# The gate's mix product on GpSimd, the head sums in two pieces, and a new order of all stages

## The diff under test

One of the five mix products, the gate's (`mu3a`, `mu3b`), is no longer made by VectorE: ScalarE copies the bank into `mx`, and GpSimd multiplies by `delta` there and then adds `x`. The head sums run in two pieces of two quarters each, with one semaphore step per piece; those that wait for them count in halves. The whole `SCHEDULE` is in a new order, with other stage offsets, and so the PSUM banks are dealt out anew. `dv_mus` has eight parts instead of ten (6 and 7 are gone).

```diff
 SCHEDULE = [
...
+    ("dv_h2", 0, -44), ("act_store", 0, -55), ("pe_pv", 1, -15), ("gp_kv", 2, -58), ("sp_zg", 0, -21), ("dv_mus", 5, -42),
+    ("act_c", 0, -53), ("pe_yT", 0, -17), ("dv_scan", 8, -43), ("dv_scan", 9, -43), ("act_d", 0, -53), ("pe_yT", 1, -17),
+    ("gp_add", 0, -57), ("sp_spread", 12, -22), ("dv_scan", 10, -43), ("act_sq", 0, -54), ("pe_red", 0, -16),
+    ("dv_prod", 1, -43), ("gp_kv", 3, -58), ("act_th", 0, -53), ("dv_h2", 1, -44), ("pe_ffn", 0, -17),
+    ("sp_spread", 13, -22), ("dv_prod", 2, -43), ("act_zr", 0, -52), ("pe_ffn", 1, -17), ("dv_scan", 11, -43),
+    ("gp_gate", 0, -59), ("act_c", 1, -53), ("dv_mus", 8, -42), ("pe_z", 0, -14), ("sp_spread", 14, -22),
+    ("dv_scan", 12, -43), ("act_c", 2, -53), ("pe_fT", 0, -17), ("dv_mus", 9, -42), ("gp_add", 1, -57), ("act_rg", 0, -54),
+    ("dv_prod", 3, -43), ("sp_spread", 15, -22), ("pe_fT", 1, -17), ("dv_scan", 13, -43), ("act_th", 1, -53),
+    ("gp_kv", 4, -58), ("dv_scan", 14, -43), ("pe_red", 1, -16), ("act_y", 0, -54), ("dv_yl", 0, -44),
...
 ]
```

```diff
             def shift_difference(n, _):
...
+                wait(pool, p_mul, n.times(1))
                 pool.wait_ge(p_col, n.times(1, 1))
...
             def mix_add(n, a):
                 emptied(pool, n, f"mu{a}b")
                 m = mx[:, (1 + a) % MXRING, :, :]
+                if MIXES[a] == MIX_G:
+                    nc.gpsimd.tensor_tensor(m, m, delta[:, :, :], ALU.mult).then_inc(p_mul, 1)
+                    pool.wait_ge(p_mul, n.times(1, 1))
                 nc.gpsimd.tensor_tensor(m, m, xT[:, n.off % 2, :, 1:TB + 1], ALU.add).then_inc(p_add, 1)
...
             def carry(j, m):
...
-                act.wait_ge(pe_red, j.times(VT, m + 1 - VT))
+                act.wait_ge(pe_red, j.times(2, m // 2 - 1))
...
+            def gate_mix(n, i):
+
+                if i == 0:
+                    filled(act, n, "pw")
+                take(n, f"mu3{'ab'[i]}", mx[:, (1 + 3) % MXRING, 2 * i:2 * i + 2, :], lambda w: w[:, :].rearrange("p (f t) -> p f t", f=2))
...
-                    if a >= 2:
-                        filled(dve, n, ("pw", "pw", "pk")[a - 2])
+                    if a == 2 or a == 4:
+                        filled(dve, n, "pw" if a == 2 else "pk")
...
-            def reduce_heads(j, m):
-
-                if m % 2 == 0:
-
-                    wait(pe, v_ob, j.times(2, m // 2 - 1))
-                pe.wait_ge(v_p, j.times(PAIRS, VG // 2 * (m + 1)))
-                for hh in range(HH):
-                    for vi in range(VG):
-                        ins = nc.tensor.matmul(O[m // 2][NH * vi:NH * vi + NH, (m % 2) * TB:(m % 2) * TB + TB],
-                                               head_sel[:, hh, 0, :], state[:, VG * m + vi, hh, 0:TB],
-                                               start=(hh == 0), stop=(hh == HH - 1), tile_position=(0, NH * vi))
+            def reduce_heads(j, i):
+
+                wait(pe, v_ob, j.times(2, i - 1))
+                pe.wait_ge(v_p, j.times(PAIRS, VG * (i + 1)))
+                for m in (2 * i, 2 * i + 1):
+                    for hh in range(HH):
+                        for vi in range(VG):
+                            ins = nc.tensor.matmul(O[i][NH * vi:NH * vi + NH, (m % 2) * TB:(m % 2) * TB + TB],
+                                                   head_sel[:, hh, 0, :], state[:, VG * m + vi, hh, 0:TB],
+                                                   start=(hh == 0), stop=(hh == HH - 1), tile_position=(0, NH * vi))
                 ins.then_inc(pe_red, 1)
```

More of the change, by code:

```diff
@@ new lines @@
+    ("dv_scan", 12, -43), ("act_c", 2, -53), ("pe_fT", 0, -17), ("dv_mus", 9, -42), ("gp_add", 1, -57), ("act_rg", 0, -54),
+    ("dv_prod", 3, -43), ("sp_spread", 15, -22), ("pe_fT", 1, -17), ("dv_scan", 13, -43), ("act_th", 1, -53),
+    ("gp_kv", 4, -58), ("dv_scan", 14, -43), ("pe_red", 1, -16), ("act_y", 0, -54), ("dv_yl", 0, -44),
+    ("sp_spread", 0, -21), ("pe_pg", 0, -15), ("dv_yl", 1, -44), ("act_c", 3, -53), ("gp_kv", 5, -58), ("dv_scan", 15, -43),
+    ("pe_zr", 0, -14), ("act_zr", 1, -52), ("dv_prod", 4, -43), ("sp_spread", 1, -21), ("pe_var", 0, -16),
@@ new lines @@
+    ("gp_add", 2, -57), ("act_t2", 0, -52), ("dv_prod", 5, -43), ("dv_prod", 6, -43), ("pe_pg", 1, -15),
+    ("act_agT", 0, -51), ("dv_prod", 7, -43), ("sp_spread", 2, -21), ("gp_kv", 6, -58), ("pe_mus", 0, -14),
+    ("act_ew", 0, -52), ("dv_out", 0, -44), ("dv_out", 1, -44), ("pe_proj", 4, -15), ("act_s1", 0, -51), ("dv_zl", 0, -41),
+    ("gp_add", 3, -57), ("sp_spread", 3, -21), ("act_n1", 0, -51), ("pe_zr", 1, -14), ("dv_ob", 0, -43), ("dv_ob", 1, -43),
+    ("act_mu", 0, -52), ("pe_proj", 0, -14), ("gp_kv", 7, -58), ("sp_spread", 4, -21), ("dv_scan", 0, -42),
@@ new lines @@
+    ("act_k", 0, -52), ("pe_agT", 0, -13), ("dv_scan", 1, -42), ("dv_gate", 0, -42), ("act_mu", 1, -52),
+    ("gp_delta", 0, -56), ("pe_mus", 1, -14), ("sp_spread", 5, -21), ("dv_scan", 2, -42), ("act_xT", 0, -51),
+    ("pe_w2", 0, -14), ("dv_scan", 3, -42), ("gp_add", 4, -57), ("act_xT", 1, -51), ("dv_mus", 0, -41), ("pe_lora", 0, -13),
+    ("sp_spread", 6, -21), ("dv_mus", 1, -41), ("act_s2", 0, -54), ("pe_wo", 0, -16), ("dv_on", 0, -43),
+    ("gp_mix0", 0, -56), ("act_n2", 0, -54), ("dv_gate", 1, -42), ("pe_mus", 2, -14), ("sp_spread", 7, -21),
@@ new lines @@
+    ("dv_scan", 4, -42), ("act_v", 0, -52), ("gp_bonus", 0, -58), ("dv_ruk", 0, -42), ("pe_proj", 1, -14),
+    ("act_v", 1, -52), ("dv_scan", 5, -42), ("sp_spread", 8, -21), ("pe_mus", 3, -14), ("dv_mus", 2, -41),
+    ("act_yT", 0, -54), ("gp_kv", 0, -57), ("dv_agl", 0, -40), ("pe_wo", 1, -16), ("act_yT", 1, -54), ("dv_mus", 3, -41),
+    ("sp_spread", 9, -21), ("pe_xT", 0, -13), ("dv_zg", 0, -41), ("act_bs", 0, -53), ("gp_kv", 1, -57), ("dv_prod", 0, -42),
+    ("pe_xT", 1, -13), ("act_mx0", 0, -51), ("dv_lora", 0, -40), ("sp_spread", 10, -21), ("gp_sq", 0, -58),
@@ L75 @@
+    ("pe_bs", 0, -15), ("act_f", 0, -54), ("dv_lora", 1, -40), ("dv_scan", 6, -42), ("pe_mus", 4, -14), ("act_f", 1, -54),
+    ("dv_scan", 7, -42), ("sp_spread", 11, -21), ("gp_gather", 0, -55), ("pe_pv", 0, -14), ("act_z", 0, -51),
+    ("dv_mus", 4, -41),
 ]
@@ L282, in tower_kernel @@
         p_add = sem("mixed")
+        p_mul = sem("gate_mix_scaled")
         a_th = sem("gate_tanh_done")
@@ L736, in _ @@
             whole_run({"act_agT": lora_rows, "act_s1": stats1, "act_n1": norm1, "act_s2": stats2, "act_n2": norm2, "act_xT": x_turned,
-                       "act_mx0": mix0_scale, "act_c": carry, "act_z": z_tanh, "act_zr": z_rows, "act_t2": decay_tanh, "act_ew": decay_exp,
+                       "act_mx0": mix0_scale, "act_c": carry, "act_z": z_tanh, "act_zr": z_rows, "act_mu": gate_mix, "act_t2": decay_tanh, "act_ew": decay_exp,
                        "act_d": decay, "act_k": k_out, "act_v": v_out, "act_th": gate_tanh, "act_bs": bonus_sums, "act_sq": squares,
@@ L877, in scan @@
                     if j.off % PER_SEQ == 0:
-                        wait(dve, pe_red, j.times(VT, v // VG + 1 - VT))
+                        wait(dve, pe_red, j.times(2, v // (2 * VG) - 1))
                         nc.vector.memset(state[:, v:v + VG, :, 0:1], 0.0).then_inc(v_c, 1)
@@ L917, in sum_o @@
                 dve.wait_ge(p_bv, j.times(1, 1))
-                dve.wait_ge(pe_red, j.times(VT, 2 * i + 2))
+                dve.wait_ge(pe_red, j.times(2, i + 1))
                 o = ob[:, j.off % 2, 2 * i:2 * i + 2, :]
```

## What the kernel has to compute

```python
h = W[x] + einsum('bsr,rd->bsd', A[x], B)
x = layernorm(h)
delta = pad(x[:, :-1], one row ahead) - x
z = tanh((x + delta * mu_x) @ Wx1).reshape(Bn, Ln, 5, 32)
mus = einsum('blnr,nrd->blnd', z, Wx2)
mr, mw, mk, mv, mg = (mus[:, :, i] for i in range(5))
r = (x + delta * mr) @ Wr
w = tanh((x + delta * mw) @ Ww1) @ Ww2 + bw
k = (x + delta * mk) @ Wk
v = (x + delta * mv) @ Wv
g = (x + delta * mg) @ Wg
decay = exp(-exp(w))
def step(S, inp):                                   # per head
    kv = kt[..., :, None] * vt[..., None, :]
    ot = einsum('bhk,bhkv->bhv', rt, S + bonus[None, :, :, None] * kv)
    return (S * dt[..., :, None] + kv, ot)
o = normalised over the 16 values of a head, * gn_w + gn_b
h = h + (o * (g * sigmoid(g))) @ Wo
h = h + (layernorm(h) @ sign(weight).T) * alpha + bias
```

## Where the time went without the edit

| what | value |
|---|---|
| median of 3 runs | 1646.44 us (1644.45 to 1646.46) |
| the profiled execution | 1645.95 us, span 1644.2 us |
| mean granted clock of TensorE | 0.989 |
| PE busy | 1592.7 us (97%) |
| DVE (VectorE) busy | 1505.4 us (92%) |
| POOL (GpSimd) busy | 1351.7 us (82%) |
| ACT (ScalarE) busy | 1059.0 us (64%) |
| mix product from PSUM, L863, DVE, 128x512, x320 | 209.7 us, 680 ns each |
| mix addition, L422, POOL, 128x1024, x160 | 350.4 us, 2190 ns each |
| key-value product, L433, POOL, 128x1024, x256 | 604.5 us, 2369 ns each |
| scan, L891, DVE, 128x256, x1024 | 688.7 us, 729 ns each |
| head sums, L1125, PE, x2048 | 131.9 us busy |
| chain that ended last | PE 84%, POOL 4%, ACT 3%, DMA 3% |

### Its profile

How to read it: one execution, slowest core, us unless ns; L and a number is a source line. 1 busy time by engine, 2 the same in 40 slices (tenths; PEclk the granted TensorE clock), 3 DMA queues, 4 the chain that set the end, 5 groups by cost and what they waited for, 6 DMA issues and landing times.

```text
span 1644.2 us, 28410 instructions
## 1 busy us (share of the span) xinstructions
PE 1592.7 (97%) x9736; PEld 1241.4 (76%) x9736; DVE 1505.4 (92%) x2366; ACT 1059.0 (64%) x2120; POOL 1351.7 (82%) x718
## 2 busy tenths in 40 slices
PE   5879999999999999999999999999999999999978
PEld 5767777877777887777787777778777777877756
DVE  5489999999999999999999999999999999999983
ACT  3347666767666676766667676667766666767444
POOL 4578888988888898888899888889888888988860
PEclk8989999999999999999999999999999999999989
DMA  8334565554455554445555445655544555544450
GB/s 272 71 76 80 118 134 113 120 104 98 107 126 126 111 127 100 95 109 133 121 113 120 93 107 115 134 114 120 111 95 106 123 130 111 126 101 99 92 109 27
DMA packets 169471, 184.52 MB, mean 112 GB/s; under 512 B 19441, under 2 KB 154225, under 8 KB 169201
## 3 DMA queue, kind: packets, MB, share of 16 engines
q1 hardware_dynamic: 155488, 144.95, 43.6%
q0 software_dynamic: 5120, 20.98, 4.8%
q10 hardware_dynamic: 8720, 16.78, 2.8%
HBM read 29.53 MB, written 16.78 MB: 28 GB/s over the span
## 4 chain that ended last, share of the span: by engine, by line
PE 84%; POOL 4%; ACT 3%; DMA 3%; SPq 2%; DVE 2%; issue 1%; DVEq 0%; POOLq 0%; ACTq 0%
PE W L965 32%; PE W L1165 13%; PE W L1180 7%; PE O L1125 7%; PE R L965 6%; PE W L1046 4%; PE W L1062 4%; PE W L972 3%; SPq L360 2%; POOL kv L433 2%; DMA vB<-vT 2%; PE W L1189 2%; PE W L1113 1%; PE W L1105 1%; DMA wv_s<-in_wv 1%
## 5 line engine op out<-in xcount | busy, mean ns | idle before, releaser
L891 DVE TENSOR_TENSOR_SCAN state<-DK,state,kv 128x256 f32<-128x256 f32 x1024 | 688.7, 729 | 20.3 <-POOL kv L433 18.5
L433 POOL TENSOR_TENSOR kv<-vB,kT 128x1024 f32<-128x1024 f32 x256 | 604.5, 2369 | 25.9 <-DMA vB<-vT 16.6
L422 POOL TENSOR_TENSOR mx<-mx,xT 128x1024 f32<-128x1024 f32 x160 | 350.4, 2190 | 156.3 <-DVE mx L863 155.9
L901 DVE TENSOR_TENSOR state<-state,R 128x1024 f32<-128x1024 f32 x256 | 303.6, 1206 | 22.1 <-PE R L965 21.0
L965 PE MATMUL W<-mx,wg_s 128*128 128x256 f32 x1024 | 231.4, 379 | 0.0
L1165 PE MATMUL W<-wo_s,yT 128*128 128x512 f32 x496 | 227.3, 601 | 0.0
L965 PE MATMUL W<-mx,wv_s 128*128 128x256 f32 x1024 | 226.3, 379 | 0.1
L863 DVE TENSOR_TENSOR mx<-W,delta 128x512 f32<-128x512 f32 x320 | 209.7, 680 | 16.4 <-PE W L1046 16.0
L965 PEld LDWEIGHTS W<-mx,wg_s 128*128 128x128 f32 x1024 | 194.4, 190 | 26.4
L965 PEld LDWEIGHTS W<-mx,wv_s 128*128 128x128 f32 x1024 | 192.2, 190 | 25.1 <-issue 0.3
L1165 PEld LDWEIGHTS W<-wo_s,yT 128*128 128x128 f32 x496 | 92.9, 197 | 96.2 <-issue 96.2
(11 more groups left out here) (128 smaller groups left out, 2952.6 us busy)
## 6 DMA issues: line engine op xcount, KB each, us to landing
vB<-vT SPq DMA_DIRECT2D x1024, 128.0 KB, 3.3
out_h<-h ACTq DMA_DIRECT2D x31, 512.0 KB, 5.0
zs<-zs SPq DMA_DIRECT2D x32, 64.0 KB, 1.9
state<-in_wx SPq DMA_DIRECT2D x1, 1280.0 KB, 7.7
h<-in_tok,idx_u POOLq DMA_INDIRECT x64, 5.9
wv_s<-in_wv SPq DMA_DIRECT2D x1, 1024.0 KB, 15.9
state<-in_w_ffn_t SPq DMA_DIRECT2D x1, 1024.0 KB, 18.9
state<-in_w_ffn SPq DMA_DIRECT2D x1, 1024.0 KB, 21.3
```

The source lines that it names most:

```text
L422: nc.gpsimd.tensor_tensor(m, m, xT[:, n.off % 2, :, 1:TB + 1], ALU.add).then_inc(p_add, 1)
L433: nc.gpsimd.tensor_tensor(kv[:, at:at + 2, :, :], vB[:, slot:slot + 2, :, :], kT[:, j.off % 2:j.off % 2 + 1, :, :].to_broadcast([P, 2, HH, ...
L891: ins = nc.vector.tensor_tensor_scan(state[:, v, hh, 1:TB + 1], d_t[:, hh, :], kv[:, v % KVRING, hh, :], state[:, v, hh, 0:1], ALU.mult, A ...
L901: nc.vector.tensor_tensor(s, s, R[:, :].rearrange("p (m a t) -> p m a t", m=1, a=HH).to_broadcast([P, 2, HH, TB]), ALU.mult)\
```

## Forecast, written ahead of the run

The prediction took TensorE alone to bound the kernel away from its ends. From 1646.4 us it took 4 us for fewer seams and added 1 us for the ends: about 1643 us, range 1633 to 1654.

## On the chip

New time over old: 1.0395, so slower.

The kernel after takes 1712.07 us (median of 4 runs, 1701.77 to 1715.8) against 1645.45 us before: a ratio of 1.0395, 95% interval 1.0372 to 1.0417. That is 67 us more, where the forecast was 1643 us with a range of 1633 to 1654.

The account below looks back on a forecast made before the run.

Parts of the forecast that it names:

- The bound: Away from the kernel's two ends: TensorE alone bounds it, busy 399.89 of 400 us between 800 and 1200 us.
- VectorE's relief: In mid-run: taking two 680 ns instructions a block off VectorE, 44 us in all, leaves idle time, not kernel time.
- All stay below PE, so I expect no steady wait: Per block in mid-run: VectorE about 45 us and GpSimd about 44.5 stay below TensorE's 48, so no steady wait.
- The strongest way to the other side: Gate mix's chain on in-order GpSimd delays key-value products; TensorE waits 0.3 us a block, about 1653 us; slower: chance 0.22.
- The seams between TensorE's pieces: Around TensorE's head sums: two pairs cost 3.76 us a block against 3.88, saving 0.12, about 4 us in all.
- The ends: At the kernel's start and end: start unchanged, later last sums add some 2 us; the ends count as 1 us longer.

## Looking back

### Why the prediction was wrong

**The bound, right.** The prediction said that TensorE alone bounds the kernel before and that VectorE's relief is worth nothing. Over 29 blocks of the kernel before TensorE idles 0.55 of 1400.88 us. In the kernel after the relief did not even come, since a held-up instruction counts as busy: VectorE was busy 46.3 us a block before and 46.9 after. In the old order with only the product moved it did come (45.5 us a block), and the time rose all the same.

**"All stay below PE, so I expect no steady wait": the step that failed.** It added up busy times per block (about 45 us on VectorE and 44.5 on GpSimd, under TensorE's 48), took the rest for slack, and gave the new order of the stages no price in mid-run. Of the 67 us, 60.4 were lost there, a little in every block: a period between two variance products, one per block, grew from 48.3 us to 49.1 in 8 blocks and to 50.9 in 21. A sum of busy times sees neither an instruction that is longer because of a neighbour engine, nor the order inside an engine.

**The main cause of the measured outcome is a collision between VectorE and GpSimd.** In the new order VectorE's small instruction with two SBUF inputs (64x256, the low part of the gate's rank rows) comes up while GpSimd is at work, where before it fell into a hole of 3.74 us in GpSimd's timeline. It takes 2.50 us instead of 0.48 in 23 of 32 blocks, VectorE has hardly any idle time behind it, and TensorE's period grows from 49.1 to about 50.9 us. With that instruction alone left out, the kernel after took 1671.7 us instead of 1712.1: 40 of the 67 us, with all 29 periods at 49.1 us. The collision belongs to the order and not to the moved product: with the product back on VectorE and the new order kept, it was still 2.50 us in 21 blocks, and in the old order with the product moved it was 0.48 us in all.

**The second part, 26 us, is for the most part in the short periods.** Without that instruction 29 periods are still 22.8 us longer than before, and the ends make up the rest. The new order puts the decay product right behind the two tanh instructions that free its bank, and TensorE stands still about 0.56 us a block there. With one of the two tanh left out as well the time fell from 1671.7 to 1665.8 us; then the output projection waited for GpSimd's gating instead. So this wait is a cause of the first 6 us of the 26. Of the other 20 some 2 are at the ends, and 18 are put down to the path over GpSimd by the chain of waits; that was read, not tested.

**The strongest way to the other side, right in kind and far too small.** The prediction's rival to its own forecast held that the moved product delays GpSimd, which works in order, for 0.3 us of waiting a block and 1653 us. In the old order with only the product moved the kernel took 1701.1 us, 56 us more, with periods of 50.1 us instead of 48.3: the chain that ended last went from PE 84% to POOL 52%. GpSimd idled 6.1 us a block before, but 3.7 of them were one hole in front of an addition that waits for VectorE's product. With the product moved that hole was still 3.9 us, and the 2.4 us of the moved product stood at another place in the order. This is read from the timeline; no run put the product into the hole. The new order and this load were also not two separate costs that add up: 1701 us in one order, 1712 in the other.

**The seams between TensorE's pieces, right.** A saving of 0.12 us a block was said for two paired pieces of head sums; measured 0.14 us (3.88 against 3.74). It is worth 4 us and was buried.

**The ends, right in sign, too small.** The prediction had the start unchanged and the ends 1 us longer in all. The first variance product came 2.9 us later, the period behind the 29 was 1.75 us longer and the part behind that 1.5 us, 6 us in all.

### What to carry to other kernels

An engine's spare time is not a sum but a set of holes at fixed places: before work is moved to an engine that goes through its list in order, find the hole that it is to fill, and what the next instruction behind it feeds. In a new order, look for VectorE instructions with two SBUF inputs, and for where GpSimd will be when they come up; here one of 0.48 us cost 40 us. An instruction that is held up counts as busy, so busy shares hide it; compare the shortest and the longest time of the same instruction (0.48 and 2.51 us here). Where banks are dealt out by the order of fills, a stage can't be moved without dealing them anew: moving one decay product cost 139 us over the kernel it was put into, some 58 of them (an estimate) by a lower granted clock behind the new waits.

### What the runs showed of the hardware

The hold-up goes both ways. When VectorE's instruction started at 845.79 us and GpSimd's addition at 845.84, GpSimd's took 2.47 us instead of 2.18 and VectorE's 0.48; when they started at 894.89 and 894.93, VectorE's took 2.50 us, and GpSimd's next product 2.56 us instead of 2.37. So GpSimd loses 0.2 or 0.3 us whoever wins, and VectorE 2.0 us or nothing. The lead of VectorE's recorded start is 0.04 or 0.05 us in both kinds, so what decides is not seen in the trace.

This one event a block gives the periods two lengths. Whether it is also why runs of the kernel after span 14 us (1701.77 to 1715.8) is not shown: runs of the kernel before span 3 us in one set of four (1643.46 to 1646.46) and 6 us in another of seven (1641.87 to 1648.16), and those of the kernel without the instruction 3 us.

The other VectorE instructions of these stretches that read one operand from PSUM kept their times beside a busy GpSimd (scans 0.73 us, products 1.21 us, before and after).

TensorE's granted clock fell behind a long wait and not behind a shorter one. In the kernel with the decay product moved, 16 of the 18 waits ahead of the key projection between 400 and 1400 us were of 3.4 us, and in the 4 us around the end of each the granted clock was 0.62 to 0.81; around the two of 1.7 us it was 1.00. With the small VectorE instruction left out as well the waits there were of 1.3 us and the clock stayed at 1.00. The matmuls of that projection took 523 ns in the mean in the first kernel and 384 ns in the second.
